# Half-array products two abreast in a kernel of windowed attention, layer norms and a gated recurrence

### What is the reference?

```python
B, S, E, H, WIN = 16, 512, 256, 16, 128
qkv = jnp.einsum('bse,fe->bsf', x, w_in)
# per block of 128 queries: keys of the block and of the one before it
scores = jnp.where(valid, einsum('bhnqd,bhnkd->bhnqk', qb, k2) * D ** -0.5 + slopes * delta, -jnp.inf)
o = softmax(scores) @ v2
x1 = layernorm(x + einsum('bse,fe->bsf', o, w_out))
def step(c, xt):                                  # scan over the 16 sequences
    ft = sigmoid(xt @ wf.T + c @ uf.T + bf)
    it = sigmoid(xt @ wi.T + c @ ui.T + bi)
    gt = tanh(xt @ wc.T + c @ uc.T + bc)
    return ft * c + it * gt, None
h = tanh(einsum('tbi,oi->tbo', x1, wo) + c_final @ uo.T + bo)
out = layernorm(x1 + h)
```

### What does the change do?

A helper `abreast` takes two lists of products for two banks. In a first turn the products of one bank use rows 0 to 63 of the operands and those of the other rows 64 to 127; in a second turn, a slot later, the halves are swapped, and both banks are complete. The gates, the projections of V, half of those of Q and K, and the output product run so; the other two projections of Q and K stay on all rows. The transposes of the contexts and of the attention output and the value products stand at four places per iteration (slots 0, 5, 8 and 13), and the row of maxima is transposed by a plain product. The four banks that were `CTX`, `X`, `Y`, `Z` become two pairs that change roles each iteration. Scores run seven slots behind the raw scores, and the gates of a sequence are spread over the iterations two and three after its attention. The orders of VectorE, ScalarE, GpSimd and of the DMA queue follow. In the diff the lines that are taken out of the two orders are left out, since they stand in the kernel before.

```diff
 SLOTS = 16
-SC_LAG = 6
+SC_LAG = 7
...
+        LAST_GATES = (*SC, *PAIRS[1], *MX)
+
+        def pairs_of(t):
+
+            return PAIRS[t % 2], PAIRS[1 - t % 2]
...
             def iteration(t):
...
+                p1, p2, p3, n1 = (real(t + d) for d in (-1, -2, -3, 1))
+                (A0, A1), (B0, B1) = pairs_of(t)
...
                 def attend(slot):
...
+                    maxima(t, slot // 4, slot % 4)
...
                 attend(0)
+                if p1: normalise(t - 1, 0, A0)
                 if p2:
...
+                    ot_lo(t - 2, 0, B0)
+                    ot_lo(t - 2, 1, B1)
                 attend(1)
...
+                if n1: x_lo(t + 1, 0)
+                attend(2)
+                if n1: x_lo(t + 1, 1)
+                attend(3)
+                attend(4)
+                if p2: residual(t - 2, 0, B0)
+                attend(5)
+                if p2: residual(t - 2, 1, B1)
+                if p1: normalise(t - 1, 1, A0)
+                attend(6)
+                if p3: update(t - 3, 0)
+                attend(7)
+                if p2:
+                    statistics(t - 2, 0)
+                    statistics(t - 2, 1)
+                attend(8)
+                if p2: moments(t - 2)
                 if p3: update(t - 3, 1)
...
+                if p1: normalise(t - 1, 2, A0)
+                if n1: qk_lo(t + 1, 0, B0)
                 if p3: c_lo(t - 3, 0)
...
+                if n1: qk_lo(t + 1, 1, B1)
+                attend(9)
                 if p3: c_lo(t - 3, 1)
...
                 attend(10)
...
+                if p2: layernorm(t - 2)
                 attend(11)
...
                 attend(12)
...
+                if n1: qk_lo(t + 1, 2, B0)
                 attend(13)
...
+                if n1: qk_lo(t + 1, 3, B1)
+                if p1: normalise(t - 1, 3, A0)
+                if p2:
+                    x1_lo(t - 2, 0, B0)
+                    x1_lo(t - 2, 1, B1)
                 attend(14)
...
                 attend(15)
...
@@ -868,6 +891,21 @@
                     ins = te.matmul(out_, w, m, start=(first and n == 0), stop=(last and n == len(todo) - 1))
                 if s is not None:
                     ins.then_inc(s, 1)
+
+            def abreast(p, q, turn, s, opens=True):
+
+                rows = (LOW, HIGH) if turn == 0 else (HIGH, LOW)
+                if turn == 1:
+                    pe.wait_ge(half_ready, halves[0])
+                for n in range(len(p)):
+                    for (out_, w, m), r in zip((p[n], q[n]), rows):
+                        final = turn == 1 and n == len(p) - 1
+                        ins = te.matmul(out_, w(r), m(r), start=(turn == 0 and opens and n == 0), stop=final, skip_group_check=True)
+                        if final:
+                            ins.then_inc(s, 1)
+                if turn == 0:
+                    halves[0] += 1
+                    ins.then_inc(half_ready, 1)
...
+            def qk_halves(t, k, bank):
+                col = E * (k % 2) + 128 * (k // 2)
+                return [(bank[:, :], lambda r, a=a, c=c: Win[r, a, c, col:col + 128], lambda r, b=b, c=c: xT[r, t % 2, b, c, :])
+                        for c in range(KC) for a, b in PASSES]
+
+            def v_halves(t, half, bank):
+                return [(bank[:, E * (n % 2):E * (n % 2) + E], lambda r, a=a, c=c, n=n: xT[r, t % 2, a, c, n * WIN:(n + 1) * WIN],
+                         lambda r, b=b, c=c: Win[r, b, c, 2 * E:3 * E])
+                        for n in (2 * half, 2 * half + 1) for c in range(KC) for a, b in PASSES]
+
+            def out_halves(half, bank):
+                return [(bank[:, E * (n % 2):E * (n % 2) + E], lambda r, a=a, c=c, n=n: oT[r, a, c, n * WIN:(n + 1) * WIN],
+                         lambda r, b=b, c=c: Wout[r, b, c, :])
+                        for n in (2 * half, 2 * half + 1) for c in range(KC) for a, b in PASSES]
+
+            def gate_halves(k, bank, state_first=False):
+                col = E * (k % 3) + 128 * (k // 3)
+                x_part, state_part = ([(bank[:, :], lambda r, a=a, c=c, w=w: w[r, a, c, col:col + 128], lambda r, b=b, c=c, m=m: m[r, b, c, :])
+                                       for c in range(KC) for a, b in PASSES] for w, m in ((Wg, x1T), (Ug, cT)))
+                return state_part + x_part if state_first else x_part + state_part
+
             def project_qk(t, k, bank):
...
             def iteration(t):
...
+                p1, p2, p3, n1 = (real(t + d) for d in (-1, -2, -3, 1))
+                (A0, A1), (B0, B1) = pairs_of(t)
...
                 def attend(slot):
...
+                    raw_scores(t, slot // 4, slot % 4)
                     st, g, s = scored_at(t, slot)
                     if real(st):
                         scores(st, g, s)
...
                 attend(0)
...
+                if p1:
+                    freed(pe, (x1lo_done, 2, t - 3, 1), (qklo_done, 4, t, 3))
+                    max_transpose(t - 1, 3, A0)
+                    freed(pe, (x1lo_done, 2, t - 3, 2), (qklo_done, 4, t, 4))
+                    values(t - 1, 1, A1)
+                    wait(pe, maxrow_done, 4, t - 1, 4)
+                    ctx_transpose(t - 1, 0, A0)
                 if p2:
...
+                    wait(pe, gate_done, 6, t - 3, 1)
+                    o_transpose(t - 2, 0, B0)
+                    freed(pe, (gate_done, 6, t - 3, 2), (ctx_done, 4, t - 1, 1))
+                    o_transpose(t - 2, 1, B1)
+
+                attend(1)
+                if p3:
+                    g2, g3 = gate_halves(2, A0), gate_halves(3, A1)
+                    wait(pe, o_done, 4, t - 1, 1)
+                    wait(pe, ctx_done, 4, t - 1, 2)
+                    abreast(g2, g3, 0, None)
+                attend(2)
+                if p3: abreast(g2, g3, 1, f_ready)
+
+                attend(3)
+                if p2:
+                    o0, o1 = out_halves(0, B0), out_halves(1, B1)
+                    wait(pe, otlo_done, 2, t - 2, 2)
+                    abreast(o0, o1, 0, None)
+                attend(4)
+                if p2: abreast(o0, o1, 1, op_ready)
+
+                attend(5)
+                freed(pe, (gate_done, 6, t - 3, 3), (o_done, 4, t - 1, 1), (qklo_done, 4, t, 3))
+                max_transpose(t, 0, A0)
+                if p1:
+                    freed(pe, (gate_done, 6, t - 3, 4), (ctx_done, 4, t - 1, 2))
+                    values(t - 1, 2, A1)
+                    wait(pe, maxrow_done, 4, t, 1)
+                    ctx_transpose(t - 1, 1, A0)
+
+                attend(6)
+                if p3:
+                    g4, g5 = gate_halves(4, B0), gate_halves(5, B1)
+                    wait(pe, y_done, 2, t - 2, 2)
+                    abreast(g4, g5, 0, None)
+                attend(7)
+                if p3: abreast(g4, g5, 1, f_ready)
+
+                attend(8)
+                freed(pe, (o_done, 4, t - 1, 2), (maxrow_done, 4, t, 1))
+                max_transpose(t, 1, A0)
+                if p1:
+                    wait(pe, ctx_done, 4, t - 1, 3)
+                    values(t - 1, 3, A1)
+                    wait(pe, maxrow_done, 4, t, 2)
+                    ctx_transpose(t - 1, 2, A0)
                 if n1:
...
+                    freed(pe, (gate_done, 6, t - 3, 5), (y_done, 2, t - 2, 1), (maxrow_done, 4, t - 1, 3), (qklo_done, 4, t, 1))
+                    project_qk(t + 1, 0, B0)
+                    freed(pe, (gate_done, 6, t - 3, 6), (y_done, 2, t - 2, 2), (ctx_done, 4, t - 1, 1), (qklo_done, 4, t, 2))
+                    project_qk(t + 1, 1, B1)
+
+                attend(9)
+                v0, v1 = v_halves(t, 0, A0), v_halves(t, 1, A1)
+                freed(pe, (o_done, 4, t - 1, 3), (maxrow_done, 4, t, 2))
+                freed(pe, (ctx_done, 4, t - 1, 4), (qklo_done, 4, t, 4))
+                abreast(v0, v1, 0, None)
+                attend(10)
+                abreast(v0, v1, 1, v_ready)
+
+                attend(11)
                 if n1:
...
+                    q2, q3 = qk_halves(t + 1, 2, B0), qk_halves(t + 1, 3, B1)
+                    wait(pe, qklo_done, 4, t + 1, 2)
+                    abreast(q2, q3, 0, None)
+                attend(12)
+                if n1: abreast(q2, q3, 1, qk_ready)
+
+                attend(13)
+                wait(pe, v_done, 2, t, 1)
+                max_transpose(t, 2, A0)
+                values(t, 0, A1)
+                if p1:
+                    wait(pe, maxrow_done, 4, t, 3)
+                    ctx_transpose(t - 1, 3, A0)
                 if p2:
...
+                    freed(pe, (qklo_done, 4, t + 1, 3), (gate_done, 6, t - 3, 5))
+                    x1_transpose(t - 2, 0, B0)
+                    freed(pe, (qklo_done, 4, t + 1, 4), (gate_done, 6, t - 3, 6))
+                    x1_transpose(t - 2, 1, B1)
+
+                attend(14)
                 if p2:
...
+                    g0, g1 = gate_halves(0, A0, state_first=True), gate_halves(1, A1, state_first=True)
```

(212 more changed lines are left out.)

277 lines of the change are left out of this document (68 added, 209 removed).

### Where does the old version spend its time?

The page is one execution under the profiler, slowest core; times in us unless marked ns, Lnnn a source line. Parts: engine busy times, 40 slices in busy tenths (PEclk is TensorE's granted clock), DMA queues, the critical chain, the costliest instruction groups (busy, mean ns, idle before and its releaser), DMA issues.

```text
span 1061.8 us, 22111 instructions
## 1 busy us (share of the span) xinstructions
PE 941.6 (89%) x7576; PEld 710.8 (67%) x7576; DVE 766.2 (72%) x2882; ACT 551.6 (52%) x1101; POOL 361.9 (34%) x621
## 2 busy tenths in 40 slices
PE   3278899999999999999999999999999989788995
PEld 2155667676767676767676767676767757567884
DVE  6367667878786868686868686868787777336885
ACT  5044545555555555555555555555555454414876
POOL 2024333333333333333333333334343333300443
PEclk9688989999999999999999999999999999899998
DMA  6845353535353544445353536262626240103664
GB/s 191 188 136 153 114 152 92 159 94 157 104 150 111 140 121 119 142 111 151 99 158 93 157 88 160 84 176 81 180 61 165 77 100 2 41 20 99 189 209 139
DMA packets 92942, 131.74 MB, mean 124 GB/s; under 512 B 12008, under 2 KB 46696, under 8 KB 92832
## 3 DMA queue, kind: packets, MB, share of 16 engines
q1 hardware_dynamic: 92832, 130.34, 43.5%
HBM read 78.84 MB, written 50.33 MB: 122 GB/s over the span
## 4 chain that ended last, share of the span: by engine, by line
PE 57%; DVE 17%; ACT 9%; POOL 6%; issue 5%; SPq 3%; DMA 2%; ACTq 0%; POOLq 0%; DVEq 0%
PE bank L868 34%; PE bank L925 8%; PE bank L884 7%; DVE bank L652 5%; PE bank L906 3%; PE bank L933 3%; POOL Pt L348 2%; ACT Pt L427 2%; POOL Pt L350 2%; DVE y L694 2%; PE bank L964 2%; DVE gate L707 2%; DVE max_q L652 1%; ACT oT L444 1%; DVE c L709 1%
## 5 line engine op out<-in xcount | busy, mean ns | idle before, releaser
L652 DVE CUSTOM_DVE_ANT_0 bank<-bank,mask 128x256 f32<-128x256 f32 (+1 forms) x1024 | 368.7, 422 | 155.3 <-PE bank L884 154.1
L348 POOL TENSOR_SCALAR_AFFINE_SELECT Pt<-Pt 128x512 f32<-128x512 f32 x256 | 169.4, 662 | 588.0 <-ACT Pt L427 588.0
L427 ACT ACTIVATE Pt<-bank 128x512 f32<-128x512 f32 (+1 forms) x512 | 250.9, 545 | 170.0 <-PE bank L906 169.9
L884 PE MATMUL bank<-Ks,Qs 58*128 58x256 f32 (+1 forms) x1024 | 141.5, 336 | 43.6 <-DMA Ks<-parts_dram 23.4
L884 PEld LDWEIGHTS bank<-Ks,Qs 58*128 58x128 f32 x1024 | 84.1, 189 | 130.4 <-issue 88.0
L868 PE MATMUL bank<-x1T,Wg 128*128 128x512 f32 x576 | 158.6, 412 | 1.6 <-DVE x1T L625 1.6
L868 PE MATMUL bank<-cT,Ug 128*128 128x512 f32 x576 | 152.0, 401 | 3.7 <-DVE cT L625 3.7
L350 POOL TENSOR_SCALAR_AFFINE_SELECT Pt<-Pt 128x384 f32<-128x384 f32 x256 | 149.3, 583 | 0.0
L652 DVE DVE_READ_ACCUMULATOR2_ANT max_q<- 128x1 f32 x1024 | 144.3, 141 | 0.0
L925 PE MATMUL bank<-Pt,Vp 128*32 128x256 f32 (+1 forms) x2048 | 115.7, 369 | 12.1 <-POOL Pt L350 12.0
L868 PEld LDWEIGHTS bank<-cT,Ug 128*128 128x128 f32 x576 | 106.0, 190 | 26.2 <-DVE cT L625 4.1
(11 more groups left out here) (101 smaller groups left out, 1121.4 us busy)
## 6 DMA issues: line engine op xcount, KB each, us to landing
parts_dram<-qk_parts SPq DMA_DIRECT2D x128, 256.0 KB
Qs<-parts_dram SPq DMA_DIRECT2D x128, 128.0 KB, 2.6
Ks<-parts_dram SPq DMA_DIRECT2D x128, 128.0 KB, 2.8
xt_raw<-in_xt SPq DMA_DIRECT2D x16, 512.0 KB, 3.8
Qs<-parts_dram SPq DMA_DIRECT2D x128, 64.0 KB, 2.6
Ks<-parts_dram SPq DMA_DIRECT2D x128, 64.0 KB, 2.7
x_res<-in_x SPq DMA_DIRECT2D x16, 512.0 KB, 6.1
x_dram<-y SPq DMA_DIRECT2D x16, 512.0 KB, 3.3
```

Source lines behind the costliest of these rows:

```text
L348: gp.affine_select(out=p4[:, :, 0:128], in_=p4[:, :, 0:128], compare_op=ALU.is_ge, fill=0.0, base=0, pattern=[[0, 4], [1, 128]], channel_m ...
L427: sc.activation(probabilities(g, 2 * pair + odd)[:, S * a:S * a + n], SC[odd][:, 0:n], ACT.Exp).then_inc(exp_done, 1)
L652: ins = ve.tensor_tensor_reduce(out=raw, in0=raw, in1=mask[:, keys], scale=1.0, scalar=MASKED, op0=ALU.add, op1=ALU.max, accum_out=max_q[: ...
L884: ins = te.matmul(MX[odd][:, 256 * (n % 2):256 * (n % 2) + 256][:, keys], Qs[rows, 2 * g + pair, n * WIN:(n + 1) * WIN], Ks[rows, 2 * g + ...
```

### How fast was the old version?

| what | value |
| --- | --- |
| time, median of 3 runs | 1065.08 us (1063.71 to 1067.06) |
| time of the profiled execution | 1063.56 us |
| span of the profiled execution | 1061.8 us |
| TensorE matmuls, busy | 941.6 us (89%), 7576 instructions |
| TensorE weight loads, busy | 710.8 us (67%), 7576 instructions |
| VectorE, busy | 766.2 us (72%) |
| ScalarE, busy | 551.6 us (52%) |
| GpSimd, busy | 361.9 us (34%) |
| one iteration in the middle, from one transpose of `o_tok` to the next | 54.7 us |
| waits of TensorE matmuls for VectorE's maxima in all; the longest | 19.2 us in 37 waits, 1.6 us |

### What did the forecast say?

TensorE was taken to bound the middle of the run. Per iteration -1.2 + 0.5 - 1.8 + 1.5 = -1.0 us, over 13 iterations -13 us; 1065 - 13 + 3 = 1055 us, range 1014 to 1098.

### Did it help?

Change in run time: -2.8%.

| what | before | after |
| --- | --- | --- |
| time, median | 1065.99 us (1063.71 to 1067.06) | 1036.08 us (1031.44 to 1036.92) |
| profiled execution, its own time | 1063.56 us | 1031.44 us |
| its span | 1061.8 us | 1029.7 us |
| TensorE matmuls, busy | 941.6 us, 7576 instructions | 914.9 us, 9500 instructions |
| VectorE, busy | 766.2 us | 768.7 us |

The ratio to the kernel before is 0.9717, with a 95% interval of 0.9687 to 0.9747: 2.8% faster. The profiled execution of the new kernel is the fastest of its runs, 4.6 us under the median, so differences of spans say a little more than the medians do. Its mean granted clock was 0.957 where the other runs of the new kernel had 0.947 to 0.949; the runs of the kernel before had 0.959 to 0.967.

The account below looks back on a forecast made before the run.

Parts of the forecast that it names:

- what it costs TensorE to change between products on 64 and on 128 rows: Twelve of sixteen slots no longer change the array's shape: 12 x 0.15, 1.8 us won per iteration.
- the waits: Uneven slots, raw scores waiting for VectorE's maxima of the slot before: 1 to 2 us of new waits per iteration, 1.5.
- The normal rate of a product: Six full 512-column products take 1.50 us, a pair of halves 0.22 to 0.25: 0 to 2.5 us won per iteration, 1.2 middle.
- The loss on products of 256 columns: 48 pairs per iteration at 0.16 us against 0.14: 0 to 1 us lost, 0.5 in the middle.
- the deeper pipeline: At the end of the run, more gates and output products with less attention beside them: some 3 us given back.
- The rival of the prediction: Half's weights not loaded behind its own stream: 512-column pair 0.28 us, 2.5 us more per iteration, about 1103 us; slower 0.37.

### Why was the prediction wrong about the size?

The kernel became faster, as forecast, but by 30 us and not by 10; the range held the measured time. Two terms of its sum were mis-sized: what it costs TensorE to change between products on 64 and on 128 rows (0.15 us per slot forecast, 0.38 measured), and the waits (1.5 us per iteration more forecast, 0.6 less measured, because the waits of the old order were left out).

**The main cause.** TensorE pays each time the array goes from products on 64 rows to products on all 128 and back. The kernel before did that in every slot, between scores on 64 rows and products on 128; the new kernel stays on 64 rows in twelve of its sixteen slots. When only the products were put back on all 128 rows, with the new order of all engines kept, the time was 1066.46 us, that of the kernel before (ratio 1.0007, 0.9993 to 1.0021), against 1036.08 us with halves, with a mean granted clock of 0.947 to 0.953 in all runs of both but one: the halves carry the whole 30 us. When the halves stayed and a product of two columns on all 128 rows was put ahead of each group of them, the time was 1068.53 us; the same product on 64 rows gave 1039.92 us. So 28.6 us hang on the shape of one tiny product, that is on two changes of shape per slot.

**What a change costs.** The prediction took 0.15 us per slot, from one row: six products behind scores were 0.1 us longer than six behind their like. A slot of gates takes 3.66 us with full products and 3.28 us with halves, 0.38 us for going in and coming out, 0.1 us on each of four groups: the raw scores, the scores, the first six products and the last six. The price was mis-sized by a factor of two and a half: the two groups of scores went in with 0.05 us together where they cost 0.2, and the 0.1 us on the last six products was taken for a part of their normal rate.

**Where the price is not saved.** Twelve slots at 0.38 us would make 4.6 us per iteration, but the new kernel's iteration is only 2.1 us shorter than with full rows (51.77 against 53.89). Over the same ten iterations the five slots 9 to 13 took 15.0 us together with halves and 14.9 with full products: there the raw scores wait for VectorE's maxima, and shorter products only make the wait longer. The 2.1 us come from the other slots.

**The normal rate of a product.** The prediction took 1.50 us for six full products of 512 columns, "behind their like", and hoped for 0.22 to 0.25 us for a pair. That row was the second of two groups, with scores behind it, so it already held a change of shape. Where four such groups stood in a row the inner two took 1.39 and 1.40 us, just what twelve halves take in the new kernel. Its middle value for this term, 1.2 us per iteration, is near the 1.4 us that fourteen groups give at 0.1 us, but the reason was another one: halves are not quicker than full products, they only stand beside products of their own shape.

**The loss on products of 256 columns.** The prediction expected 0.5 us lost per iteration, since four scores took 0.34 us and a half could therefore cost 0.08 us however short. It was a gain: twenty-four halves take 1.43 us, 0.06 us each, where twelve full products between scores took 1.60 us. The 0.34 us of four raw scores were not the floor of a half product but again a change of shape; without it they take 0.24 us. By the starts of the groups, the twelve slots saved 1.9 us on products and 1.4 us on scores per iteration against the same order on full rows (28.80 against 30.70, and 9.44 against 10.82).

**The new waits.** 1.5 us per iteration of waits for VectorE were forecast, and 1.92 us came, in the short slots as foreseen: 0.45 and 0.44 us at 526 us, 0.66 and 0.38 us at 532 us of the new kernel's trace. What the prediction left out is that the old order had 2.5 us of waits of its own that the new order takes away: 0.90 us for `y`, 0.59 for the context eviction, 0.56 for the window and 0.47 for maxima. In sum the waits fell, from 2.53 to 1.95 us: the order alone brought them down to 0.85 us, and the shorter slots of the halves brought 1.1 us back. One more cost was left out, 1.0 us per iteration for values and transposes (10.57 to 11.59 us). It comes with the order, since it is there with full rows too (11.52 us); why it arises was not tested.

**The end and the start.** 3 us were forecast for the deeper pipeline, and the end is 15 us longer: from the last raw score to the second phase 80.3 us against 65.2. As the gates moved up to three iterations behind the attention, TensorE is busy there with gates for 53.8 us against 40.7, with output products for 6.1 against 3.0, and with values for 6.6 against 4.9, less some waits. With full rows and the new order it was 80.4 us, so this belongs to the order. The prediction did not count the other side: what trails behind at the end is missing at the start. With full rows the first three iterations had 908 matmuls where the kernel before had 1021, yet they took 147.3 us against 149.4. The mean granted clock there was 0.78 against 0.89. With levels of 1.2 and 2.4 GHz that is about 65 us at the lower level against 33, and since work takes at most twice as long there, the 32 us more cost up to 16 us (an estimate from these two stretches; TensorE also waited in them). In the twelve iterations that follow, all at 1.00, the order wins 10 us. So the order alone is worth nothing in time, but the longer end is not the whole reason: the lower clock at the start may have cost as much. Why the clock stayed low longer was not tested. What stood ahead of it: from 40 to 60 us TensorE was busy for 13.3 us before, with projections between the raw scores, and for 10.6 us with full rows in the new order, with raw scores that waited for the maxima.

**The sum.** Per iteration -2.96 us came in place of -1.0: products and scores -3.4 us where -2.5 had been forecast, waits -0.6 where +1.5 had, values and transposes +1.0 where nothing had. So of the sum's miss per iteration the waits are the larger part and the price of the changes the smaller, while the gain itself is that of the changes. The spans show -46.9 us from the first to the last raw score, of which 9.1 in the first three iterations at a granted clock of 0.83 against 0.89, then +15.1 us, and +0.1 us in the second phase.

The rival of the prediction, weights of a half that are not loaded behind its own stream, at 0.28 us for a pair and 1103 us in all, did not occur: pairs of 512 columns took 1.40 / 6 = 0.23 us.

The Trainium skill has the rule behind this, in "TensorEngine Tiling (Array Packing)", section Tiling Modes: changing the tiling mode, as opposed to only the tile, drains TensorE. By that rule the scores on 64 rows and the products on 128 are two modes, and the traces agree: groups next to such a change were about 0.1 us longer, and groups of full products with their like on both sides were not (1.39 and 1.40 us). The same page's section Performance Considerations names tiling for contractions of at most 64. In this case it paid for contractions of 256 that were cut into halves, not through more columns at once but because the neighbours were on halves already; the measurement decides for this kernel.

What stays open: how the 0.1 us on each side divides into waiting for the array to empty and loading of weights that could not be done ahead. No run here parts the two. It was also not tried to keep the order of the kernel before and run it with halves; the two banks of a pair need the new order of banks.

### What carries over to other kernels?

Where a small group on 64 rows alternates with larger ones on 128, look at the start-to-start time of each group beside both kinds of neighbour before taking any of them as its normal price; the quickest, with its like on both sides, is the price, and the rest is the change. A change in and out cost 0.38 us of a slot of 3.7 us here, and making the large products in pairs of halves removed it without streaming a column less. It is saved only where TensorE sets the pace: five slots that waited for VectorE became no shorter. When a new order lets work trail further behind, count that work in the tail (15 us more here) and take it off the first iterations, and look at the granted clock there: with 113 matmuls fewer they were only 2 us shorter, at 0.78 of the clock against 0.89.

### What was not expected of the hardware?

Two halves abreast, each with its own load of 128 columns of weights, took 0.23 us for 512 columns and 0.12 us for 256, as full products do with one load (six of 512 columns among their like took 1.40 us, and twelve of 256 took 1.41 us in the second phase of the kernel before, from 974.16 to 975.57 us); the second load per pair cost nothing that shows. A group of halves could also begin before the last score product did. Its first product starts at 506.52 us, between three score products from 506.34 us on and the fourth at 506.56 us:

```profile
506.34 0.39 PE L943 MATMUL bank<-Qs,Ks 59*128 59x256 f32 x3
506.52 0.33 PE L903 MATMUL bank<-Wout,oT 64*128 64x256 f32 x1
506.56 0.22 PE L943 MATMUL bank<-Qs,Ks 59*128 59x128 f32 x1
```

One more product of two columns on 64 rows takes 0.03 us from start to start among its like, and the slot grows by 0.10 us (3.28 to 3.38), since the halves behind it take 1.47 us in place of 1.40. On all 128 rows between products on 64 it takes 0.20 us, and the slot grows by 0.39 us (to 3.67), with 0.1 us each on the group ahead of it and on the one behind.
